# Attention in an adaLN block: scores of two steps at a time in three PSUM buffers, and half of the value projection made by quarter tiles inside the attention loop

**Profile.** One profiled execution on the slowest core, in us unless ns is written; L12 is line 12 of the kernel. 1 busy time (PEld: TensorE's weight loads), 2 busy tenths in 40 slices (PEclk: granted clock), 3 DMA queues, 4 the chain that ended last, 5 costly groups with the idle time before them and its releaser, 6 DMA issues.

```text
span 901.6 us, 12291 instructions; the slowest of 8 cores (897.5 to 901.6 us)
## 1 busy us (share of the span) xinstructions
PE 768.1 (85%) x3432; PEld 250.9 (28%) x3432; DVE 617.1 (68%) x921; ACT 685.5 (76%) x815; POOL 86.2 (10%) x86
## 2 busy tenths in 40 slices
PE   0204669999999999998999999999999898779877
PEld 0101224322222223222222223222222222324332
DVE  3599772155676688769676666776665575788885
ACT  0056454599999988998998999999999994544452
POOL 1310000010010010001001000000000100233331
PEclk9956789999999999999999999999999999989999
DMA  8999353150042234134226210421100530355534
GB/s 225 300 174 203 78 71 48 24 85 7 17 82 79 71 76 75 54 88 80 75 63 129 79 33 14 58 43 41 23 8 17 161 126 24 94 150 155 151 105 164
DMA packets 84097, 79.98 MB, mean 89 GB/s; under 512 B 63168, under 2 KB 71360, under 8 KB 83008
## 3 DMA queue, kind: packets, MB, share of 16 engines
q1 hardware_dynamic: 59024, 50.35, 21.4%
q0 software_dynamic: 25008, 28.85, 15.7%
HBM read 60.31 MB, written 8.39 MB: 76 GB/s over the span
## 4 chain that ended last, share of the span: by engine, by line
PE 59%; DVE 14%; ACT 10%; issue 8%; DMA 5%; DVEq 2%; ACTq 1%; SPq 0%; POOL 0%; POOLq 0%
PE PS L805 24%; PE PS L795 15%; PE PS L822 10%; ACT pr L409 6%; PE PS L751 5%; DMA wst<-wmod 4%; DVE x L698 2%; DVE hr L731 2%; DVE hr L728 2%; ACT jkb L424 2%; PE PS L904 2%; PE PS L829 1%; DMA x2T<-yr 1%; DVE bst L473 1%; ACTq L395 1%
## 5 line engine op out<-in xcount | busy, mean ns | idle before, releaser
L409 ACT ACTIVATE pr<-PS,negB 128x1024 bf16<-128x1024 f32 x512 | 542.4, 1123 | 24.5 <-PE PS L796 23.3
L805 PE MATMUL PS<-pr,vt 128*128 128x512 bf16 x1024 | 309.3, 384 | 0.5 <-ACT pr L409 0.4
L822 PE MATMUL PS<-x2T,wqk 128*128 128x512 bf16 x464 | 176.4, 380 | 3.3 <-DVE gbr L651 1.4
L570 DVE COPY ot<-PS 64x512 f32<-64x512 f32 x64 | 44.0, 688 | 100.5 <-PE PS L805 100.2
L577 DVE RECIPROCAL rt<-rt 128x256 f32<-128x256 f32 x64 | 107.5, 1721 | 0.1
L795 PE MATMUL PS<-q_st,k_st 64*128 64x512 bf16 x256 | 98.1, 384 | 7.1 <-ACT pr L409 3.6
L795 PE MATMUL PS<-q_sw,k_sw 64*128 64x512 bf16 x256 | 98.5, 385 | 4.1 <-ACT pr L409 1.2
L796 PE MATMUL PS<-q_st,k_st 64*128 64x512 bf16 x256 | 99.0, 387 | 0.0
L796 PE MATMUL PS<-q_sw,k_sw 64*128 64x512 bf16 x256 | 98.8, 387 | 0.0
L805 PEld LDWEIGHTS PS<-pr,vt 128*128 128x128 bf16 x1024 | 63.1, 97 | 110.3 <-issue 103.7
L904 PE MATMUL PS<-wtf,qT 128*128 128x512 bf16 x256 | 61.5, 398 | 16.6 <-DVE x L705 16.6
(11 more groups left out here) (121 smaller groups left out, 775.1 us busy)
## 6 DMA issues: line engine op xcount, KB each, us to landing
wst<-wmod POOLq DMA_DIRECT2D x32, 512.0 KB, 4.6
wst<-wmod SPq DMA_DIRECT2D x8, 1024.0 KB, 8.6
xt<-x SPq DMA_DIRECT2D x16, 512.0 KB, 9.5
xr<-x SPq DMA_DIRECT2D x16, 512.0 KB, 3.5
out<-x SPq DMA_DIRECT2D x16, 512.0 KB, 3.3
q_sw<-q_st SPq DMA_DIRECT2D x64, 64.0 KB, 2.0
wos<-wo POOLq DMA_DIRECT2D x8, 512.0 KB, 6.8
wqk<-wq POOLq DMA_DIRECT2D x8, 256.0 KB, 6.0
```

The costliest lines, as they stand in the source:

```text
L409: a.activation(pr[:, s % 4, :], bank2(2 * (s % 2)), AF.Exp, bias=negB[:, 4 * (p % 2) + qb:4 * (p % 2) + qb + 1], scale=0.125).then_inc(s_e ...
L570: v.tensor_copy(ot[val, o, :], PS[val, 4 + b % 2, :])
L805: ins = t.matmul(PS[:, 4 + (s // 8) % 2, :], vt[:, j + 8 * h, p % 4, m], pr[:, s % 4, c], start=(j == 0 and h == 0), stop=(j == 7 and h == 1))
L822: ins = t.matmul(PS[:, 6 + u % 2, :], wqk[:, up % 2, w, k, :], x2T[:, k, ub * 512:(ub + 1) * 512], start=(k == 0), stop=(k == 7))
```

**Old kernel.**

| what | us |
|---|---|
| median of 3 runs (lowest, highest) | 904.0 (903.47, 968.9) |
| profiled execution | 903.19 |
| its span, slowest core (range of the cores) | 901.6 (897.5 to 901.6) |
| busy in the span: TensorE | 768.1 (85%) |
| busy: ScalarE | 685.5 (76%) |
| busy: VectorE | 617.1 (68%) |
| 512 exponentials (line 409), busy, mean of one | 542.4, 1.123 |

**Task.**

```python
mod = (silu(c) @ wmod).reshape(8, 6, 1, -1)
sa, ca, ga, sb, cb, gb = (mod[:, i] for i in range(6))
ga, gb = (2 * (g >= 0) - 1) * maximum(abs(g), 0.25)          # both gates
h = layernorm(x) * (1 + ca) + sa
# attention on h: LayerNorm again (gamma, beta), 16 heads of 64
q, k, v = x @ Wq, x @ Wk, x @ Wv                              # [2048, 1024] each
scores = einsum('bhqd,bhkd->bhqk', q * scale, k * scale)      # 2048 x 2048 per head
out = einsum('bhqk,bhkd->bhqd', softmax(scores), v) @ Wo
x = x + ga * out
h = layernorm(x) * (1 + cb) + sb
x = x + gb * (einsum('bsi,oi->bso', quantised(h), ternary_w) + bias)
```

**Modification.** The loop issues the scores of two steps together, into three buffers of two banks (six of the eight banks), and `pr` has six buffers. The output now has one bank (6), shared with the norm, and the filler one bank (7), shared with the new value tiles and the spread of the modulation rows. Per group of eight steps TensorE has four slots of two steps: slot 0 has the last `pv` of the group before and five filler matmuls, slot 1 the norm of the filler before, three filler matmuls and the first `pv`, slots 2 and 3 three `pv` each, and slot 3 before them the values and the spread. The values of pairs 4 to 7 are no longer made in the first stage, but in groups 0 to 31 as 32 quarter tiles (8 matmuls of 256 columns each), which VectorE copies out; their weights are loaded later. The modulation sums move from groups 8 to 39 to groups 18 to 33, 36 to 43 and 48 to 55. VectorE's work is ordered by groups.

```diff
-    pr = sb("pr", [128, 4, 1024], BF16, 160)
+    pr = sb("pr", [128, 6, 1024], BF16, 160)
...
-    PART = {1: 5, 2: 2, 3: 4, 4: 3}
-
-    SPREAD = {16: (1, 0, 0), 17: (2, 0, 1), 18: (3, 0, 2), 24: (4, 1, 0), 25: (5, 1, 1),
-              32: (6, 0, 0), 33: (7, 0, 1), 40: (8, 1, 0), 41: (9, 1, 1)}
+    PART = ((5, 18, 0), (2, 26, 1), (4, 36, 0), (3, 48, 0))
+    PARTW = {w + kc: (n, kc, j) for n, (_, w, j) in enumerate(PART) for kc in range(8)}
+
+    SPREAD = {32: (1, 0, 0), 33: (2, 0, 1), 34: (3, 0, 2), 35: (4, 1, 0), 36: (5, 1, 1),
+              44: (6, 0, 0), 45: (7, 0, 1), 56: (8, 0, 0), 57: (9, 0, 1)}
...
-            g.dma_start(wv2[:, :, :], wv_h[:, 512:1024].rearrange("(k r) c -> r k c", r=128)
-                        ).then_inc(d_v[1], 16)
             g.memset(vt0[:, :, :, 64:128], 1.0)
             g.wait_ge(s_acc, 8)
             g.memset(vt1[:, :, :, 64:128], 1.0).then_inc(s_one, 1)
             g.wait_ge(s_y, 12)
+            g.dma_start(wv2[:, :, :], wv_h[:, 512:1024].rearrange("(k r) c -> r k c", r=128)
+                        ).then_inc(d_v[1], 16)
             load_qk(1)
...
+            for h in range(58):
+                if h == 32:
+
+                    g.wait_ge(s_vl, 36)
+                    g.dma_start(gbias[:, :], fb_h.partition_broadcast(128)).then_inc(d_fb, 16)
+                if h == 34:
                     g.wait_ge(s_pv, 256)
                     for b in range(2):
                         g.dma_start(pk[:, b, :], pk_h[b * 128:(b + 1) * 128, :]).then_inc(d_pk, 16)
-                if 1 <= p < 5:
-                    for kc in range(4):
-                        mod_load(PART[p], kc, 8 * (p - 1) + kc)
-
-                g.wait_ge(s_fp, 8 * p + 2)
-                load_qk(p + 2)
-                if 1 <= p < 5:
-                    for kc in range(4, 8):
-                        mod_load(PART[p], kc, 8 * (p - 1) + kc)
+                if h + 2 in PARTW:
+                    n, kc, _ = PARTW[h + 2]
+                    mod_load(PART[n][0], kc, 8 * n + kc)
+                if h % 8 == 3 and h < 48:
+
+                    g.wait_ge(s_fp, h - 1)
+                    load_qk(h // 8 + 2)
...
-                    for n in range(8 * b, 8 * b + (8 if b < 3 else 4)):
-                        vt, i = (vt0, vt1)[n // 4 % 2], 4 * b + n % 4
+                    for n in range(4 * b, 4 * b + 4 if b < 3 else 12):
                         a.wait_ge(s_vp, n + 1)
                         a.activation(
-                            vt[:, i, :, :].rearrange("p a (t c) -> p a t c", c=64)[:, :, 0:3:2, :],
+                            vt0[:, n, :, :].rearrange("p a (t c) -> p a t c", c=64)[:, :, 0:3:2, :],
                             PS[:, 2 + n % 4, :].rearrange("p (a t c) -> p a t c", t=2, c=64),
                             AF.Copy).then_inc(s_ve, 1)
...
@@ -404,9 +404,9 @@
                 if s % 16 == 0:
                     a.wait_ge(s_nb, s // 16 + 1)
                 a.wait_ge(s_qk, s + 1)
-                if s >= 4:
-                    a.wait_ge(s_pv, s - 3)
-                a.activation(pr[:, s % 4, :], bank2(2 * (s % 2)), AF.Exp,
+                if s >= 6:
+                    a.wait_ge(s_pv, s - 5)
+                a.activation(pr[:, s % 6, :], bank2(2 * (s % 3)), AF.Exp,
                              bias=negB[:, 4 * (p % 2) + qb:4 * (p % 2) + qb + 1],
                              scale=0.125).then_inc(s_exp, 1)
...
-                v.tensor_copy(ot[val, o, :], PS[val, 4 + b % 2, :])
-                v.tensor_copy(rt[val, o, :], PS[den, 4 + b % 2, :]).then_inc(s_o, 1)
...
@@ -606,68 +606,76 @@
...
-            for s in range(NS):
-                p, r = s // 64, s % 64
...
+
+            for h in range(64):
+                p, r = h // 8, h % 8
+                if h == 0:
+                    for n in range(12, 16):
                         v.wait_ge(s_vp, n + 1)
                         v.tensor_copy(
-                            vt1[:, n - 16, :, :].rearrange("p a (t c) -> p a t c", c=64)[:, :, 0:3:2, :],
+                            vt0[:, n, :, :].rearrange("p a (t c) -> p a t c", c=64)[:, :, 0:3:2, :],
                             PS[:, 4 + n % 4, :].rearrange("p (a t c) -> p a t c", t=2, c=64)
                         ).then_inc(s_vl, 1)
-                if s >= 8 and s % 8 == 0:
-                    head_out(s // 8 - 1)
-                if s >= 16 and s % 16 in (1, 2):
...
-                if s >= 16 and s % 16 == 3:
-                    normalise(s // 16 - 1)
-
-                u = s // 8 - 1
+                else:
+                    head_out(h - 1)
...
                 if u >= 0 and unit(u) is not None:
                     w, up, ub = unit(u)
+                    n = nk[:, ub:ub + 1] if w else nq[:, ub % 2:ub % 2 + 1]
+                    v.wait_ge(s_np, norms_before(u) + 1)
+                    v.reduce_max(n, PS[:, 6, :], AX.X).then_inc(s_nm, 1)
+                    if w == 0:
+                        guard(up, ub)
+                    elif ub == 3:
+                        key_max(up)
+
+                if unit(h) is not None:
+                    w, up, ub = unit(h)
                     st = (q_st, k_st)[w][:, up % 2, ub * 512:(ub + 1) * 512]
...
+                    v.wait_ge(s_fp, h + 1)
+                    v.tensor_copy(st, PS[:, 7, :]).then_inc(s_fe, 1)
+                    v.wait_ge(s_fe, h + 1)
+                    v.tensor_tensor(sq[:, h % 2, :], st, st, ALU.mult).then_inc(s_sqr, 1)
+                if h < 32:
+                    v.wait_ge(s_vp, 17 + h)
+                    v.tensor_copy(
+                        vt1[:, h % 16, 2 * (h // 16):2 * (h // 16) + 2, :].rearrange(
+                            "p a (t c) -> p a t c", c=64)[:, :, 0:3:2, :],
+                        PS[:, 7, 0:256].rearrange("p (a t c) -> p a t c", t=2, c=64)
+                    ).then_inc(s_vl, 1)
+                if h >= 2:
+                    n = h // 2 - 1
+                    recip(n, h % 2)
+                    if h % 2 == 1:
+                        normalise(n)
+
+                if h in PARTW:
+                    n, kc, j = PARTW[h]
+                    mod_sum(kc, 8 * n + kc, j)
+                if h in SPREAD:
+                    m, _, hf = SPREAD[h]
+                    c = slice(512 * hf, 512 * hf + 512)
                     v.wait_ge(s_mp, m)
                     if m == 3:
-                        v.tensor_copy(gbr[:, :], bk[:, 0:8]).then_inc(s_me, 1)
-                    elif m in (6, 7):
-                        v.tensor_scalar(cb1[:, c], bk, 1.0, None, ALU.add).then_inc(s_me, 1)
-                    else:
-                        v.tensor_copy((sbr if m > 7 else row)[:, c], bk).then_inc(s_me, 1)
-                if s // 8 - 1 in SPREAD and s % 8 == 6:
-                    m, _, h = SPREAD[s // 8 - 1]
-                    c = slice(512 * h, 512 * h + 512)
-                    if m == 3:
+                        v.tensor_copy(gbr[:, :], PS[:, 7, 0:8]).then_inc(s_me, 1)
+                        v.wait_ge(s_me, m)
                         v.wait_ge(d_fb, 16)
                         gate(gbc[:, :], gbs[:, :], gba[:, :], gbr[:, :])
                         v.tensor_tensor(gbias[:, :], gbias[:, :], row[:, :], ALU.mult)
                         v.drain()
-                    elif m < 6:
+                    elif m in (6, 7):
+                        v.tensor_scalar(cb1[:, c], PS[:, 7, :], 1.0, None, ALU.add).then_inc(s_me, 1)
+                    elif m > 7:
+                        v.tensor_copy(sbr[:, c], PS[:, 7, :]).then_inc(s_me, 1)
+                    else:
+                        v.tensor_copy(row[:, c], PS[:, 7, :]).then_inc(s_me, 1)
                         v.wait_ge(s_me, m)
                         gate(row[:, c], gt1[:, :], gt2[:, :], row[:, c])
                         v.drain()
...
-                if p == 7 and 20 <= r < 52 and r % 4 == 0:
-                    i = (r - 20) // 4
-                    v.wait_ge(d_wo[i % 4], 16 * (i // 4 + 1))
-                    v.tensor_tensor(wop[:, i, :], wos[:, i % 4, :], row[:, :], ALU.mult
-                                    ).then_inc(s_wo, 1)
+                if 59 <= h < 63:
+                    for i in (2 * (h - 59), 2 * (h - 59) + 1):
+                        v.wait_ge(d_wo[i % 4], 16 * (i // 4 + 1))
+                        v.tensor_tensor(wop[:, i, :], wos[:, i % 4, :], row[:, :], ALU.mult
+                                        ).then_inc(s_wo, 1)
...
-                i, wvh = 4 * (n // 8) + n % 4, (wv, wv2)[n // 4 % 2]
                 for k in range(FC):
-                    ins = t.matmul(PS[:, bank, :], x2T[:, k, i * 128:(i + 1) * 128], wvh[:, k, :],
+                    ins = t.matmul(PS[:, bank, :], x2T[:, k, n * 128:(n + 1) * 128], wv[:, k, :],
                                    start=(k == 0), stop=(k == FC - 1))
                 ins.then_inc(s_vp, 1)
...
-                for n in range(8 * b, 8 * b + 4):
...
-                if b < 3:
-                    for n in range(8 * b + 4, 8 * b + 8):
```

(175 more changed lines are left out.)

6 lines of the change are left out of this document (removed).

**Estimate beforehand.** It took TensorE to bind the loop, with a ring through VectorE in groups 18 to 31. Sum: 904 - 23 (first stage) + 25 (groups 0 to 31) - 15 (groups 32 to 63) = 891 us, range 868 to 914.

**Effect.** The kernel now needs 3.3% more time.

The changed kernel takes 933.17 us (932.0 to 935.8, 4 runs) against 903.74 us before: a ratio of 1.0333, 95% interval 1.032 to 1.0347, so 29.4 us or 3.3% slower. The range given had ended at 914 us. In single executions of some kernels here (968.9 us for the kernel before) the cores of one die had a lower granted clock and took 50 to 70 us longer: the ratios and the ranges leave them out, the medians of a kernel's runs don't.

The account below looks back on a forecast made before the run.

Parts of the forecast that it names:

- the gain of 15 us forecast for the second half of the attention loop: Loop, groups 32 to 63: two steps at a time halve array-form changes, from 9.25 to about 8.75 us per group, -15 us.
- First stage: Stage before the loop: about 20 us of VectorE waits and some 3 us for later weight loading taken back, -23 us.
- three waits of VectorE: First stage: waits of 4.67, 9.37 and 5.90 us for ScalarE and TensorE, held up by value tiles, about 20 us back.
- the later load of the weights: First stage: loading the weights later, away from when the DMA engines are full, gives back some 3 us.
- Groups 0 to 31: Loop's first half: quarter tiles add 0.9 to 1.0 us of TensorE per group and a ring closes, +25 us.
- a ring of 10.3 and 11.1 us: Groups 18 to 31: chain from quarter tile through VectorE and TensorE to the next, 10.3 (even) and 11.1 us (odd).
- 9.25 us a group: Loop: length of a group before the change, against which both halves' forecasts were reckoned.
- The gain of pairing: Loop: halved array-form changes save 0.9 us per group, of which the wait for the norm's maximum gives back 0.3 to 0.6.
- The strongest way to the other side: Single output and filler banks: late VectorE copies stop TensorE, also around gates; first stage gives back only 10 us: 922 us.
- a loss of over 2%: Whole kernel: slower by over 2%, chance 0.07; within 2% had 0.53, faster by over 2% 0.40.

**Why the prediction was wrong.**

The prediction was 891 us, and the kernel took 933.17 us (903.74 us before). The sign was missed, not only the size. The step that failed is the gain of 15 us forecast for the second half of the attention loop: it lost 13.4 us.

**The main cause: a ring closed through VectorE.** VectorE works in the order of its program, and the changed program makes it wait for the quarter tile of the values (eight matmuls that TensorE now makes in each group of eight steps) before the reciprocal, the normalise and the modulation sum that are ready. The copy of the output then comes late; with one bank for output and norm (the matmul with ones), the norm, its maximum, the next pv (the matmuls with the values) and the next quarter tile all come behind it. Whether a second bank would have opened the ring too was not tried. Groups with a modulation sum took 10.2 us (even) and 11.3 us (odd), 11.20 us from one quarter tile's copy to the next. With the copy of the quarter tile moved behind the ready work, and nothing else changed, these groups took 9.49 to 9.81 us and the kernel 911.76 us instead of 933.17 us: about 21 of the 29.4 us lost (22 us by the ratios to before, 1.0087 instead of 1.0333). The Trainium skill (PSUM — Partial Sum Buffer, Engine vs sequencer instructions) says that VectorE's queue is strict FIFO; the trace agrees, with 3.12 us of idle time ahead of the copy while ready work stood behind it.

**The second cause: work moved to where TensorE binds.** A quarter tile costs TensorE 0.88 us, and with the ring opened a group was 0.87 us longer than one without a quarter tile (9.49 against 8.62 us). That is 28 us over 32 groups, and the first stage became only 19.3 us shorter. With the ring opened the kernel still took 911.76 us, against 902.44 us with all value tiles in the first stage: about 10 us of loss. The loop of the changed kernel without the quarter tiles (scores in pairs, single banks, sums and spreads at their new places) made the kernel 0.3% faster (ratio 0.997, 0.9949 to 0.9991). By the ratios to before the three parts are -2.7, +10.6 and +22.2 us and add up to the 3.3% (the medians give +9.3 and +21.4 us for the last two).

**Point by point.** An interval n is the time from the start of the copy of group n-1's output to that of group n's.

- First stage, predicted -23 us, 20 us of it from three waits of VectorE and 3 us from the later load of the weights: the guard of the first pair (the bound that its exponentials need) came 19.3 us earlier. The three waits gave back 18 us of their 19.9 us. Right in mechanism and nearly in size.
- Groups 0 to 31, predicted +25 us from a ring of 10.3 and 11.1 us and 9.5 us ahead of it: the ring was there, with 10.2 and 11.3 us, and 9.8 us ahead of it. The lengths were nearly right, and these groups became 31.7 us longer. The comparison with 9.25 us a group is close to the first half's mean (297.2 us over 32 groups, 9.29 us). But a plain group took 8.83 to 9.02 us there, and the mean was raised by six groups of up to 12.0 us (16 to 18 and 24 to 26), in which the modulation rows are spread by matmuls of their own and VectorE works on the result. The change moves these spreads into the second half.
- Groups 32 to 63, predicted -15 us: this is the step that failed, by 28 us, two thirds of the whole miss. The forecast went from 9.25 to 8.75 us a group, but these groups took 8.90 us on average before, and 9.34 us after. The change moves the spreads of the first half, with their gates (the sign and the floor of the rows), into groups 32 to 36. Intervals 33 to 36 took 36.8 us before and 47.5 us after, 10.7 us more. This cost was written down as a way to be slower and put at nothing in the sum. With the attention branch's gates left out the kernel took 924.27 us, 0.9% less. Intervals 37 to 63, where the gain should have been plain to see, took 2.7 us more: plain ones won 0.2 us each, those with the other spreads lost it again, and in three (58, 61 and 63) the granted clock fell.
- The granted clock in the loop, not foreseen at all: before it stayed at 1.00 on every core. In the changed kernel it fell for a moment in six intervals of the profiled core (24, 34, 36, 58, 61 and 63). Such an interval was 1.3 to 1.7 us longer than the same one on a core whose clock stayed up, so that some 9 of the 29.4 us passed in this way, by an estimate from these differences (six times 1.5 us). They are part of the losses above, and not beside them: five of the six lie in the second half.
- The gain of pairing, predicted 0.5 us a group (0.9 us less 0.3 to 0.6 us for the wait for the norm's maximum): a plain group went from 8.83 to 8.62 us, 0.2 us. Halving the changes between half-array and full-array matmuls does save time on TensorE (the Trainium skill, TensorEngine Tiling (Array Packing), Key Properties, says that a change of mode drains the engine; here a pair of changes cost 0.22 us, so four pairs less are about 0.86 us), but 0.64 us of it goes into waits, some 0.2 us ahead of the norm and the rest for the norm's maximum. And these are no reserve: with the wait for the maximum moved behind the next scores, plain groups stayed at 8.5 to 8.6 us, and the kernel took 900.54 us against 902.44 us. Between 180 and 460 us ScalarE then waited 8.3 us for its buffers instead of 9.9 us for scores. Eight exponentials at 1.00 us and the roots of the guard leave little below that.
- The strongest way to the other side named late VectorE copies that stop TensorE at the single banks, also around the gates, and that is what happened. Its time of 922 us was still 11 us too low: the first stage gave back 19.3 us and not 10, and the loop, which it would have had 28 us longer, became 45 us longer. The chance given to a loss of over 2% was 7%.

**What to carry to other kernels.**

In an engine with an ordered queue, put a wait behind all the work that is ready, above all where another engine waits for what comes next; here that alone was worth about 2.4%. Take the price of a group from plain groups, and count the rare long ones apart: a mean over a stretch hides stalls that a change may move and not remove. Moving work out of a stage pays what that stage's binding engine gives back, and costs its full length where it lands on a binding one.

**What was not expected of the hardware.**

Inside the loop the granted clock of TensorE had been 1.00 throughout before, on all eight cores. In the changed kernel it fell for a moment in some groups; the table of stretches (us, busy time of each engine, granted clock, DMA share, GB/s) and the timeline show it:

```profile
504.00:516.00 12.00, 9.81 (x50) 4.06 (x51) 6.95 (x15) 7.28 (x10) 0.00 (x0) 0.86 0.53 71
516.00:527.00 11.00, 10.46 (x52) 3.31 (x50) 8.83 (x13) 10.14 (x13) 0.00 (x0) 1.00 0.03 7
527.00:540.00 13.00, 11.02 (x47) 3.13 (x43) 8.93 (x14) 8.86 (x10) 0.56 (x1) 0.87 0.16 46
...
700.00:782.00 82.00, 68.89 (x320) 20.24 (x317) 49.23 (x58) 74.51 (x83) 4.20 (x8) 0.94 0.26 82
...
505.89 0.38 PE L840 MATMUL PS<-sq,onesb 128*128 128x512 bf16 x1 [2.32 <-DVE rt L571]
...
508.15 0.60 PE L800 MATMUL PS<-q_st,k_st 64*128 64x512 bf16 x1
...
508.55 0.63 PE L800 MATMUL PS<-q_st,k_st 64*128 64x512 bf16 x1
```

TensorE had stood still for 2.32 us ahead of its norm at 505.89 us, waiting for the output's copy. The score matmuls at 508.15 us and 508.55 us took 0.60 and 0.63 us instead of 0.38 us: the lower of the two levels, for a short while.

The cost can be read between the cores of this one execution. Interval 36 took 12.69 us on the five cores where the clock fell in it and 11.10 us on the other three. Interval 34 took 11.8 to 11.9 us on four cores and 10.51 us on the other four, interval 61 took 9.5 us and 8.08 us. So a fall cost some 1.5 us on top of the wait. The wait alone doesn't tell whether it comes: on the core of the profile waits of 1.84 us at 440.1 and 461.5 us passed without one, while the three falls near the loop's end (732, 759 and 776 us) came behind waits below 0.9 us each.
